# Linear attention in a six-sublayer decoder: gram products in pieces, and a new order of outputs, logits, values and transposes

## What was changed

The diff, cut to its core. GpSimd's keys_and_fine is taken apart into coarse_keys, which takes a list of levels, and fine. TensorE's gram takes a list of levels, and body puts other products between its pieces; the fourth decay sums move to the end of the body before, and the output product fills the whole bank OUT instead of one half of it. ScalarE's inverse_roots and gates move, and VectorE's residual is one instruction per group instead of two.

```diff
@@ GpSimd
-            def keys_and_fine(g, p, i):
+            def coarse_keys(g, p, i, levels):
                 seqs = slice(4 * i, 4 * i + 4)
-                for level in range(LEVELS - 1):
+                for level in levels:
...
                         ALU.mult).then_inc(c["low"], 1)
+
+            def fine(g, p, i):
...
                     gated(g - 1, 1 - p, 0)
                 if live(g):
-                    keys_and_fine(g, p, 1)
+                    coarse_keys(g, p, 1, range(LEVELS - 1))
+                    fine(g, p, 1)
                 if l:
                     gated(g - 1, 1 - p, 1)
                 if k:
                 ahead(1)
                 if live(g):
                     squares(g, p, 0)
+                ahead(2)
+                ahead(3)
+                if live(g):
                     gate_products(g, p)
-                ahead(2)
+                if n:
+                    coarse_keys(g + 1, 1 - p, 0, (0, 1, 2))
                 if live(g):
                     squares(g, p, 1)
-                ahead(3)
                 if n:
-                    keys_and_fine(g + 1, 1 - p, 0)
+                    coarse_keys(g + 1, 1 - p, 0, (3, 4))
+                    fine(g + 1, 1 - p, 0)

             def drain(n):
                 if n == 0:
@@ TensorE

-            def gram(g, p, i):
-                free_back(pe, "at", g, i, AT, 1)
-                for level in range(LEVELS):
+            def gram(g, p, i, levels, opens=False, closes=False):
+                if opens:
+                    free_back(pe, "at", g, i, AT, 1)
+                for level in levels:
...

             def mix(g, p, i):
                 await_pair(pe, "at", g, i, AT, AT)
             def output(g, i):
                 await_pair(pe, "yT", g, i, 1, 1)
-                free_back(pe, "h", g, i, 1, 1)
+                if i == 0 and g >= 1:
+                    pe.wait_ge(c["h"], 2 * g)
                 for t in range(2):
                     for f in range(2):
-                        last = nc.tensor.matmul(OUT[:, t * D:(t + 1) * D], yT[:, i, t, f * P:(f + 1) * P],
+                        last = nc.tensor.matmul(OUT[:, (2 * i + t) * D:(2 * i + t + 1) * D], yT[:, i, t, f * P:(f + 1) * P],
                                                 wout[:, f, :], start=f == 0, stop=f == 1)
                 last.then_inc(c["out_done"], 1)

             def body(g, p, ahead):
                 m, n, l, k = live(g), live(g + 1), live(g - 1), live(g - 2)
-                if k:
-                    output(g - 2, 0)
-                if m:
-                    c.await_nth(pe, "ex", g, 3, G)
-                    decay_sums(g, p, 3)
+                if n:
+                    turn_x(g + 1, 1 - p)
                 if k:
                     output(g - 2, 1)
                 if n:
-                    turn_x(g + 1, 1 - p)
+                    gate_logits(g + 1, 1 - p)
                 if l:
                     if m:
                         c.await_nth(pe, "ex", g, G, G)
                     turn(g - 1, 0, EB)
                 ahead(0)
                 if n:
-                    gate_logits(g + 1, 1 - p)
-                if n:
+                    if l:
+                        await_pair(pe, "o", g - 1, 1, 1, 1)
+                    if m:
+                        c.await_nth(pe, "vg", g, G, G)
+                    values_and_gates(g + 1, 1 - p, 0, OB)
                     if l:
                         await_pair(pe, "yT", g - 1, 0, 1, 1)
                     queries(g + 1, 1 - p)
                 if m:
-                    c.await_nth(pe, "vg", g, G, G)
+                    if n:
+                        c.await_nth(pe, "vg", g + 1, 1, G)
                     mix(g, p, 0)
+                    gram(g, p, 1, (4, 5), opens=True)
                 ahead(1)
                 if n:
                     keys(g + 1, 1 - p)
                 if m:
-                    gram(g, p, 1)
-                ahead(2)
+                    gram(g, p, 1, (0, 1))
                 if n:
                     c.await_nth(pe, "g", g + 1, 1, 1)
                     c.await_nth(pe, "za", g + 1, 1, 1)
-                    values_and_gates(g + 1, 1 - p, 0, EA)
+                    values_and_gates(g + 1, 1 - p, 1, EA)
+                if m:
+                    gram(g, p, 1, (2, 3), closes=True)
+                ahead(2)
+                if n:
                     c.await_nth(pe, "kT", g + 1, 1, 1)
-                    values_and_gates(g + 1, 1 - p, 1, EB)
-                    c.await_nth(pe, "vg", g + 1, 1, G)
+                    values_and_gates(g + 1, 1 - p, 2, EB)
+                    c.await_nth(pe, "vg", g + 1, 2, G)
                 if l:
                     if not n:
                         await_pair(pe, "yT", g - 1, 0, 1, 1)
@@ -1381,30 +1398,32 @@
                 if n:
                     if m:
                         await_pair(pe, "o", g, 0, 1, 1)
-                    values_and_gates(g + 1, 1 - p, 2, OB)
-                    c.await_nth(pe, "vg", g + 1, 2, G)
+                    else:
+                        c.await_nth(pe, "vg", g + 1, 1, G)
+                    values_and_gates(g + 1, 1 - p, 3, OB)
+                    c.await_nth(pe, "vg", g + 1, 3, G)
                     if l:
                         await_pair(pe, "yT", g - 1, 1, 1, 1)
                     decay_sums(g + 1, 1 - p, 0)
-                if m:
-                    if n:
-                        c.await_nth(pe, "vg", g + 1, 3, G)
-                    mix(g, p, 1)
+                if l:
+                    output(g - 1, 0)
                 if n:
                     c.await_nth(pe, "ex", g + 1, 1, G)
                     decay_sums(g + 1, 1 - p, 1)
-                    if m:
-                        await_pair(pe, "o", g, 1, 1, 1)
-                    else:
-                        c.await_nth(pe, "vg", g + 1, 3, G)
-                    values_and_gates(g + 1, 1 - p, 3, OB)
+                if m:
+                    if n:
+                        c.await_nth(pe, "vg", g + 1, G, G)
+                    mix(g, p, 1)
+                if n:
                     c.await_nth(pe, "ex", g + 1, 2, G)
                     decay_sums(g + 1, 1 - p, 2)
-                    gram(g + 1, 1 - p, 0)
+                    gram(g + 1, 1 - p, 0, (0, 1, 2), opens=True)
+                    c.await_nth(pe, "ex", g + 1, 3, G)
+                    decay_sums(g + 1, 1 - p, 3)
+                    gram(g + 1, 1 - p, 0, (3, 4, 5), closes=True)

             def drain(n):
                 if n == 0:
-                    output(NG - 2, 0)
                     output(NG - 2, 1)
                 if n == 1:
                     await_pair(pe, "yT", NG - 2, 1, 1, 1)
@@ ScalarE

             def body(g, p, ahead):
                 m, n, l, k = live(g), live(g + 1), live(g - 1), live(g - 2)
-                if l:
-                    inverse_roots(g - 1)
+                if m:
+                    cross(g, 0)
+                if n:
+                    inputs(g + 1, 1 - p)
                 if m:
                     gates(g, p, 0)
-                    cross(g, 0)
-                    gates(g, p, 1)
-                    decays(g, 3)
-                    gates(g, p, 2)
                 if n:
-                    inputs(g + 1, 1 - p)
+                    softplus(g + 1)
                 if l:
                     turned(g - 1, 0, EB)
                 ahead(0)
                 if n:
-                    softplus(g + 1)
+                    values_and_gates(g + 1, 1 - p, 0, OB)
                     queries(g + 1, 1 - p)
                     softplus_rest(g + 1)
                 if m:
                     outputs(g, p, 0)
+                    gates(g, p, 1)
                 ahead(1)
+                if m:
+                    gates(g, p, 2)
+                if n:
+                    values_and_gates(g + 1, 1 - p, 1, EA)
                 if m:
                     cross(g, 1)
                 ahead(2)
                 if n:
-                    values_and_gates(g + 1, 1 - p, 0, EA)
-                    values_and_gates(g + 1, 1 - p, 1, EB)
+                    values_and_gates(g + 1, 1 - p, 2, EB)
                 if l:
                     turned(g - 1, 1, EA if n else EB)
                 ahead(3)
                 if n:
-                    values_and_gates(g + 1, 1 - p, 2, OB)
+                    values_and_gates(g + 1, 1 - p, 3, OB)
                 if k:
                     normalise(g - 2, p, 0)
                 if n:
                     decays(g + 1, 0)
                 if k:
                     normalise(g - 2, p, 1)
-                    normalise(g - 2, p, 2)
+                if n:
+                    decays(g + 1, 1)
                 if m:
                     outputs(g, p, 1)
+                if k:
+                    normalise(g - 2, p, 2)
                 if n:
-                    decays(g + 1, 1)
-                    values_and_gates(g + 1, 1 - p, 3, OB)
+                    decays(g + 1, 2)
                 if k:
```

(41 more changed lines are left out.)

## What the kernel has to compute

```python
def step(S, inp):                        # one chunk of 16 tokens
    qi, ki, vi, bi = inp                 # bi: running sum of the log decays
    o_inter = einsum('bhtd,bhde->bhte', qi * exp(bi), S)
    diff = bi[:, :, :, None, :] - bi[:, :, None, :, :]
    diff = where(causal[None, None, :, :, None], diff, -inf)
    A = einsum('bhtd,bhjd,bhtjd->bhtj', qi, ki, exp(diff))
    o_intra = einsum('bhtj,bhje->bhte', A, vi)
    ...
    return (S_new, o_inter + o_intra)
...
x = _layernorm(x + _L0_attn_ref(x, L0_attn_Wq, ...), axis=-1)   # o: RMS norm, times silu gate, times Wout
```

## The kernel as it stood

| what | value |
|---|---|
| time, median of 3 runs | 1536.48 us (1534.01 to 1548.83) |
| the profiled execution's own time | 1530.52 us |
| its span in the profile | 1528.6 us |
| PE busy | 1284.3 us (84%) |
| DVE busy | 1213.7 us (79%) |
| ACT busy | 1050.6 us (69%) |
| POOL busy | 803.5 us (53%) |
| granted TensorE clock, mean of the span | 0.943 |

### One profiled run, no edit

One profiled execution on the slowest core, in us unless ns is written; L12 is line 12 of the kernel. 1 busy time (PEld: TensorE's weight loads), 2 busy tenths in 40 slices (PEclk: granted clock), 3 DMA queues, 4 the chain that ended last, 5 costly groups with the idle time before them and its releaser, 6 DMA issues.

```text
span 1528.6 us, 63791 instructions
## 1 busy us (share of the span) xinstructions
PE 1284.3 (84%) x26566; PEld 845.9 (55%) x26566; DVE 1213.7 (79%) x2629; ACT 1050.6 (69%) x2244; POOL 803.5 (53%) x1590
## 2 busy tenths in 40 slices
PE   5788888899876777776666679999999999999897
PEld 2455555566544444444333346767766666666685
DVE  2546666776546888888799979999999999999865
ACT  2446566677555788887677767777777777777655
POOL 2455465666655787877788853334433233332233
PEclk9789799999887899997899999999999999999999
DMA  7000000000000000000000000000000000000012
GB/s 199 15 3 3 2 3 3 3 4 3 3 9 9 24 17 24 17 17 17 2 2 1 2 2 3 3 3 3 3 3 10 18 18 23 17 17 17 2 43 70
DMA packets 28671, 24.28 MB, mean 16 GB/s; under 512 B 3676, under 2 KB 23906, under 8 KB 28386
## 3 DMA queue, kind: packets, MB, share of 16 engines
q1 hardware_dynamic: 28386, 20.21, 4.8%
HBM read 15.94 MB, written 4.19 MB: 13 GB/s over the span
## 4 chain that ended last, share of the span: by engine, by line
PE 40%; POOL 24%; issue 20%; DVE 9%; ACT 6%; SPq 0%; DMA 0%; POOLq 0%; DVEq 0%; ACTq 0%
PE keys_T L590 8%; PE keys_O L571 5%; POOL gla_low L1156 4%; PE keys_O L577 4%; PE keys_E L485 3%; PE keys_S L331 3%; POOL gla_yg L1186 3%; POOL cross_pairs L837 3%; POOL gla_gate L1179 2%; POOL cross_spread L804 2%; PE keys_E L528 2%; DVE ffn_hh L2011 2%; ACT keys_pT L657 2%; POOL gla_sq L1173 2%; PE keys_O L597 2%
## 5 line engine op out<-in xcount | busy, mean ns | idle before, releaser
L340 POOL TENSOR_SCALAR keys_spread<-keys_kT,keys_heads 128x512 f32<-128x512 f32 x128 | 87.0, 699 | 229.1 <-ACT keys_kT L621 229.1
L657 ACT ACTIVATE keys_pT<-keys_T 128x512 f32<-128x512 f32 x256 | 152.5, 596 | 76.5 <-PE keys_T L590 73.1
L350 DVE TENSOR_REDUCE keys_mx<-keys_S 128x16 f32<-128x1024 f32 x128 | 156.3, 1221 | 15.5 <-PE keys_S L331 13.9
L590 PE MATMUL keys_T<-ident_sb,keys_pexp 128*128 128x128 f32 x1024 | 164.9, 284 | 3.2 <-ACT keys_pT L657 2.3
L353 DVE TENSOR_TENSOR keys_pe_in<-keys_S,keys_mx 128x1024 f32<-128x1024 f32 x128 | 156.8, 1225 | 4.4
L590 PEld LDWEIGHTS keys_T<-ident_sb,keys_pexp 128*128 128x128 f32 x1024 | 112.3, 141 | 72.3 <-ACT keys_pT L657 38.4
L673 ACT ACTIVATE keys_pexp<-keys_pe_in 128x1024 f32<-128x1024 f32 x128 | 134.8, 1053 | 0.1
L710 DVE RECIPROCAL keys_rinv<-keys_O 128x128 f32<-128x128 f32 x128 | 120.5, 941 | 0.1
L1631 DVE COPY_PREDICATED gla_at<-gla_node,gla_GP 128x256 f32<-128x256 int32 x128 | 65.2, 510 | 57.8 <-ACT gla_at L1483 54.4
L1156 POOL TENSOR_TENSOR gla_low<-gla_ex,gla_kT 128x128 f32<-128x128 f32 x160 | 72.0, 482 | 54.4 <-ACT gla_ex L1474 54.4
L571 PEld LDWEIGHTS keys_O<-keys_pT,keys_vz 128*32 128x32 f32 x4096 | 63.0, 109 | 64.5 <-ACT keys_pT L657 64.1
(11 more groups left out here) (290 smaller groups left out, 3767.8 us busy)
## 6 DMA issues: line engine op xcount, KB each, us to landing
context<-in_ctx_T SPq DMA_DIRECT2D x32, 256.0 KB, 2.7
xs<-in_x SPq DMA_DIRECT2D x8, 512.0 KB, 7.1
out_x<-xs SPq DMA_DIRECT2D x16, 256.0 KB, 2.3
keys_mask_q<-keys_mask_b SPq DMA_DIRECT2D x64, 1.0 KB
keys_bias_right_f<-in_alibi_right SPq DMA_DIRECT2D x1, 512.0 KB, 3.8
ffn_w<-in_L_ffn_w_gate_T SPq DMA_DIRECT2D x1, 256.0 KB, 4.8
ffn_w<-in_L_ffn_w_up_T SPq DMA_DIRECT2D x1, 256.0 KB, 5.0
ffn_w<-in_L_ffn_w_down_T SPq DMA_DIRECT2D x1, 256.0 KB, 5.9
```

What stands on the lines that cost most here:

```text
L350: nc.vector.tensor_reduce(m, quads(S), X, ALU.max).then_inc(c["mx"], 1)
L590: last = nc.tensor.transpose(T[:, j * P:(j + 1) * P], pexp[:, t % 2, (4 * half + j) * P:(4 * half + j + 1) * P], sh.ident[:, :])
L657: nc.scalar.activation(pT[:, t % 2, 4 * half:4 * half + 4, :].rearrange("q n k -> q (n k)"), T[:, :], ACT.Copy).then_inc(c["pT"], 1)
```

## A guess before measuring

The prediction took linear attention to be bound by a ring through all engines, with TensorE close behind. 15 x (26.9 - 23.3) = 54 us less gave 1482 us, range 1450 to 1518.

## Timing with the edit

Faster: a run takes 3.5% less time than it did.

| | before | after |
|---|---|---|
| time, median of 4 runs each | 1539.57 us (1534.01 to 1548.83) | 1484.53 us (1481.47 to 1490.95) |
| the profiled execution's own time | 1530.52 us | 1490.95 us |
| its span | 1528.6 us | 1489.1 us |

The ratio is 0.9645, 95% interval 0.9612 to 0.9678: 55 us less by the medians. The two profiled executions are only 39.6 us apart, since the one of before lies under its median and the one of after above.

The account below looks back on a forecast made before the run.

Parts of the forecast that it names:

- A ring through all engines: Linear attention: a cyclic dependence over all engines sets its 16 groups' time, 26.9 us each, with TensorE close behind.
- waiting and clock lost after waiting: Linear attention: the part of each group's time beyond TensorE's own work at full clock, about 5 us.
- The three places at which the change should shorten the ring: Linear attention: fourth decay sums ready early, first half placed without a residual, only two of five coarse keys behind GpSimd's squares.
- Gram pieces with long products between them: TensorE in linear attention: fill time it stood waiting and should hold the clock up; no size of its own.
- TensorE's own 21.6 us: Linear attention: floor per group, TensorE's own work at full clock, 0.96 x 22.49 us.
- The dense stretch: Linear attention before the change: groups at full clock, 22.49 us each, TensorE busy 24.18 of 25.2 us.
- 23.3 us per group: Linear attention: likeliest group time after the change, where it was 26.9; 15 x (26.9 - 23.3) = 54 us less.
- The 1466 us for dense groups throughout: Linear attention: if every group runs as the dense ones do, the kernel takes 1466 us or a little less.
- The rival: TensorE's first transposes wait for the exponential behind inverse roots: 1.5 us net per group, about 1560 us; slower 0.06.

## Looking back

### Why the prediction was right in time and wrong in its main reason

The forecast was 1482 us, faster, within 1450 to 1518; measured were 1484.53 us. Below, a gram is TensorE's burst of 384 instructions for the products of queries and keys of half a group, and the time of a group goes from one gate product on GpSimd to the next. The steps, one by one:

- "A ring through all engines" bounds the linear attention, about 5 us per group of "waiting and clock lost after waiting". The size was right, the first half of the cause was not. The main cause of the 55 us is TensorE's instruction supply: its instructions arrive in pages of 256, the next page was usable about 3.45 us (median) after a page border, and a gram in one piece can pass two borders 1.3 to 2.5 us apart. Between 45 and 440 us TensorE then stood 0.6 to 2.0 us, 20 times for 26.9 us, and its granted clock fell to the lower level after 13 of the 20. In the changed kernel 22 of the 32 grams still hold two borders, but mostly 2.9 us or more apart, and 11 such gaps with 10.1 us are left. Two pairs of runs show the cause from both sides. With the new order kept and only the grams put back into one piece, the kernel took 1520.48 us, so the pieces carry about 38 us (30 to 47). With the old order kept and only 164 idle products added, which move the page borders so that no gram holds two, it took 1500.87 us, 36 us less than before (26 to 47); with 330 of the same products at the same places, where 21 of the 32 grams hold two, it took 1551.03 us.
- The three places at which the change should shorten the ring (early fourth decay sums, the place free of a residual, fewer keys behind the squares) are the step that failed. The prediction gave them no share of their own, and the runs leave them little. Over 12 to 13 groups the grams waited 5.0 us for their decayed keys and queries in the changed kernel and 4.2 us before; a wait of the output product for the residual, 3.7 us in 3 groups, is gone. The new order with whole grams gained 16 us (9 to 23), but not by shorter waits: over 15 groups TensorE stood 61.4 us, where it stood 52.6 before, and was busy 332.4 us instead of 348.5, with some 43 us at the lower clock instead of 65. Why the clock fell less often there is not settled. With whole grams in both orders and idle products that leave no gram two borders, the new order took 1496.27 us and the old 1500.87, a difference of 4.6 us that lies inside the intervals. The shortest groups take 22.2 to 22.5 us in the old order and 21.8 to 22.2 us in the new.
- "Gram pieces with long products between them let TensorE fill the time in which it stood waiting, which should also hold the clock up": the clock held, as said. Over 15 groups TensorE ran some 24 us at the lower level instead of 65, and its busy time for the same work fell by 16.8 us. But the time filled was in the main not a wait on another engine; the long products take few instructions, so that the next page arrives during them. The one wait on an engine that the pieces cover is of the new order's own making: with whole grams TensorE waited 11.1 us in 12 groups for the exponential ahead of the fourth decay sums, and that cost little, as the shortest groups took 22.0 to 22.5 us with it.
- "It can't go below TensorE's own 21.6 us" held: the shortest group is 21.82 us with 21.08 busy, so the floor was put some 0.5 us too high. The dense stretch that gave the number was taken as a matter of the clock; it was a run of groups in which no gram held two borders.
- 23.3 us per group, 54 us in all: by the gate products of the two profiled executions 23.9 us per group were measured, and 42.5 us over 15 groups; by the medians 55 us. That 54 and 55 lie so close is luck in part, since the profiles give less and the way to it was another. The 1466 us for dense groups throughout take the saving 16 times where the sum takes it 15 times, which would give 1470.
- The rival, a stall of TensorE's first transposes behind the inverse roots and the fourth exponential, exists, but in 3 groups and not in all: 7.0 us in total, longest 3.2. The same transposes waited for the exponential before as well, 4.7 us in 3 groups, longest 3.8, so the change added 2.3 us. In the changed kernel those are groups in which VectorE sets up another stage first, so that the mean square comes late. At 251 us the logarithm of the roots had waited 4.47 us for it, and the clock fell.

The Trainium skill, page "Runtime: NRT & Kernel Launch", section "Instruction fetch mechanics", says that instructions are refilled in blocks of 16 KiB, 256 instructions, and that the cost of crossing a border is mostly hidden. The first agrees with this trace (16 KiB transfers, gaps at 194 modulo 256). The second holds by count, as 41 of the 61 borders between 45 and 440 us passed without a gap over 0.4 us, but not for two borders in one gram: the other 20 crossings cost 1.35 us each on average, before the clock's share.

### What to carry to other kernels

Where TensorE stands in the middle of a burst of small matmuls and the profile names no one it waits for, number its instructions: if the gaps repeat at one number modulo 256 beside transfers of the instruction queue, it is the instruction supply. Long products between pieces of the burst were the cure here, and so was moving the borders. A kernel with such bursts also changes its time when a few instructions are added far ahead of them, so an edit should be judged by its gaps at page borders before its order is praised or blamed. Groups of the same kernel that differ by 20% with the same work are worth an explanation before a forecast is built on either of them.

### What the runs showed of the hardware

- A page of 256 TensorE instructions was usable 3.45 us (median of 19, 2.39 to 4.05) after the border before it: 1.01 us to the start of its transfer, 1.08 us of transfer, 1.41 us until TensorE went on. Before the change, all 20 borders that came 1.3 to 2.5 us after the one ahead of them made a gap, and none that came 2.6 us or more after it; in the other runs gaps are found up to 3.9 us after it.
- An f32 product of 32 rows and 32 columns is two weight loads and two matmuls in the trace, so four of those 256; a group of 96 such products in a gram is one and a half pages.
- The granted clock went to the lower level after 13 of the 20 gaps (0.54, 0.50 and 0.89 in the three windows after the one at 260 us). It stayed at 1.00 after the other 7, among them gaps as long as 1.92 us at 112 us and 1.88 us at 198 us.
